# Weighting k on VectorE in its copy out of PSUM, moving the state decay to VectorE, and reordering v and the gates' rows

### What does this kernel compute?

```python
h = pe[x]                                    # 8 sequences, embedding of 128
h = h + mlstm(layernorm(h))                  # 256 inner channels, 8 heads of 32, conv of 4 taps
h = h + experts(layernorm(h))                # 8 experts, the best 2 per token

# inside mlstm, per head, chunk by chunk (C, n, m carried from chunk to chunk)
m_new = maximum(g + m, a.max(-1))
kbar  = k * exp(a - m_new)                   # a weight per token
C_new = exp(g + m - m_new) * C + kbar.T @ v  # a decay per head
n_new = exp(g + m - m_new) * n + kbar.sum(-2)
Smat  = (q @ k.T) * scale * exp(logD - m_comb)
num   = (q * scale * exp(vecB + m - m_comb)) @ C + Smat @ v
h     = num / (maximum(abs(den), exp(-m_comb)) + eps)
```

### What does the change do?

- k is multiplied by its weight as VectorE copies it out of PSUM (two passes); ScalarE's plain copy of k and GpSimd's weighting of v are gone, and the state update multiplies the weighted k with the plain v.
- The decay of the state is a fifth row of factors, turned into columns with the other four; it is no longer broadcast through DRAM. VectorE decays the state, in place of GpSimd.
- TensorE projects the second half of v and gates before the first scores, and turns the gates before the attention of the first sequence. ScalarE and VectorE take v, gates and exponentials in an order to match, and VectorE computes the gates' rows before the first head sums; the normalisation of older rows comes after them.
- The order "heads normalised, then taps" at the end of a step and the start of the next one is as it was.

```diff
+            def weigh_k(st):
+                wait(dve, cols_kept, 1, st, 1)
+                for j in range(2):
+                    wait(dve, k_T, 2, st, j + 1)
+                    wait(dve, update_out, G, st.prev, G)
+                    V.tensor_tensor(k_tm[:, 2 * j:2 * j + 2, :].rearrange("p b (h e) -> p (b h) e", h=NH), PJ[j][:, :].rearrange("p (r e) -> p r e", e=DH),
+                                    cols[st.g][:, 3, j * GH // 2:(j + 1) * GH // 2].unsqueeze(2).broadcast_to([P, GH // 2, DH]), ALU.mult).then_inc(k_tm_kept, 1)
+
+            def decay_state(st):
+                wait(dve, state_kept, G, st.prev, G)
+                V.tensor_tensor(state_d[...], state[st.g][...],
+                                cols[st.g][:, 4, :].unsqueeze(2).broadcast_to([P, GH, E1]), ALU.mult).then_inc(state_decayed, 1)
...
 # TensorE, attend: the state update
                     last = T.matmul(u[:, k * HPK * E1:(k + 1) * HPK * E1], k_tm[:, b, k * P:(k + 1) * P],
-                                    v_w[:, at:at + HPK, :].rearrange("p h e -> p (h e)"), start=True, stop=True)
+                                    own_blocks(v1[st.g])[:, b * KT + k], start=True, stop=True)
...
 # TensorE, slot
                 if pv.exists:
                     project_down(pv, False)
+                if not is_last(st):
+                    project_vg(nx, (2, 3))
                 score(st, 0)
                 if ppp.exists:
                     rank(ppp)
-                if not is_last(st):
-                    project_vg(nx, (2, 3))
                 score(st, 1)
+                if not is_last(st):
+                    turn_gates(nx)
                 attend(st, 0)
-                if not is_last(st):
-                    turn_gates(nx)
...
 # VectorE, slot
                     gate_output(pv)
+                weigh_k(st)
+                if not is_last(st):
+                    bias_gates(nx, (0, 1))
                 if ppp.exists:
                     choose(ppp)
-                if not is_last(st):
-                    bias_gates(nx, (0, 1))
+                decay_state(st)
                 if pv.exists:
                     add_residual(pv)
-                weigh_scores(st, range(0, 4))
+                if not is_last(st):
+                    bias_gates(nx, (2, 3))
+                weigh_scores(st, range(0, 2))
+                if not is_last(st):
+                    sigmoid_gates(nx)
+                weigh_scores(st, range(2, 4))
                 if ppp.exists:
                     place_rows(ppp)
-                if not is_last(st):
-                    bias_gates(nx, (2, 3))
-                    sigmoid_gates(nx)
                 weigh_scores(st, range(4, 8))
+                if not is_last(st):
+                    gate_rows(nx)
+                sum_heads(st, 0)
                 if pp.exists:
                     normalise_rows(pp)
-                sum_heads(st, 0)
-                if not is_last(st):
-                    gate_rows(nx)
...
 # ScalarE
-                A.activation(row_stab[:, L:RW], row_stab[:, L - 1:L], ACT.Exp, bias=m_carry[st.g][:, 0:1]).then_inc(row_factors, 1)
+                A.activation(row_f[:, 4, :], row_stab[:, L - 1:L].broadcast_to([GH, L]), ACT.Exp, bias=m_carry[st.g][:, 0:1]).then_inc(row_factors, 1)
...
-        MID = 2
-        LATE = 4
+        MID = 3
+        LATE = 5
...
-                keep_k_tm(st)
+                if not is_last(st):
+                    keep_v(nx, (0, 1))
                 exp_weights(st, range(EARLY if started else 0, MID))
-                if not is_last(st):
-                    keep_v(nx, (0, 1))
-                exp_weights(st, range(MID, LATE))
                 if not is_last(st):
                     keep_v(nx, (2, 3))
                     exp_gates(nx)
+                exp_weights(st, range(MID, LATE))
+                if not is_last(st):
+                    log_gates(nx)
                 if ppp.exists:
                     exp_top(ppp)
                 exp_weights(st, range(LATE, NH))
-                if not is_last(st):
-                    log_gates(nx)
...
 # GpSimd, slot
-                    weigh_v(st.next)
                     mask(st.next)
-                    decay_state(st.next)
```

More of the change, by code:

```diff
@@ L95, in build @@
     GH = G * NH
-    RW = L + 1
     VT = 10
@@ L124, in build @@
     table_po = nc.dram_tensor("table_po", (VOCAB, PO), F32, kind="Internal").ap()
-    stab_dram = nc.dram_tensor("stab_dram", (2, GH * RW), F32, kind="Internal").ap()
+    stab_dram = nc.dram_tensor("stab_dram", (2, GH * L), F32, kind="Internal").ap()
     with ExitStack() as ctx:
@@ L182, in mix @@
                 return mixer_ctx.enter_context(nc.sbuf_tensor(name, shape, dt))
-            decay = [mix(f"decay{g}", [P, GH, RW]) for g in range(2)]
+            decay = [mix(f"decay{g}", [P, GH, L]) for g in range(2)]
             y = mix("y", [P, KT, GT])
@@ L211, in build @@
             v1 = [mix(f"v1{g}", [P, G, KT, HPK, HPK, E1]) for g in range(2)]
-            v_w = mix("v_w", [P, GH, E1])
             gates = mix("gates", [P, G, 2, NH])
@@ L222, in build @@
             m_carry = [mix(f"m_carry{g}", [GH, 1]) for g in range(2)]
-            row_f = mix("row_f", [GH, 4, L])
-            row_stab = mix("row_stab", [GH, RW])
-            cols = [mix(f"cols{g}", [P, 4, GH]) for g in range(2)]
+            row_f = mix("row_f", [GH, 5, L])
+            row_stab = mix("row_stab", [GH, L])
+            cols = [mix(f"cols{g}", [P, 5, GH]) for g in range(2)]
             state = [mix(f"state{g}", [P, G, NH, E1]) for g in range(2)]
@@ L345, in build @@
         masked = sem("masked")
-        v_weighted = sem("v_weighted")
         state_decayed = sem("state_decayed")
@@ L489, in stabilisers @@
             def stabilisers(st):
-                wait_apart(sp, (pe_in, 16), (row_factors, 4 * st.n + 4))
+                wait_apart(sp, (pe_in, 16), (row_steps, 5 * st.n + 5))
                 wait_dma(sp, decay_in, st.before)
-                sp.dma_start(stab_dram[st.g].rearrange("(r w) -> r w", w=RW), row_stab[:, :]).then_inc(stab_out[st.g], 16)
+                sp.dma_start(stab_dram[st.g].rearrange("(r w) -> r w", w=L), row_stab[:, :]).then_inc(stab_out[st.g], 16)
                 wait_dma(sp, stab_out, st)
@@ L718, in turn_factors @@
                         wait(pe_, xn_T_kept, 1, st.prev.prev.prev, 1)
-                for j in range(4):
+                for j in range(5):
                     last = T.transpose(SC[3][:, j * GH:(j + 1) * GH], row_f[:, j, :], ident[0:GH, 0:GH])
@@ L746, in attend @@
                     wait(pe_, k_tm_kept, 2, st, 2)
-                    wait(pe_, v_weighted, 1, st, 1)
                 if b >= 2:
@@ L750, in attend @@
                 for k in range(KT):
-                    at = b * NH + k * HPK
                     last = T.matmul(u[:, k * HPK * E1:(k + 1) * HPK * E1], k_tm[:, b, k * P:(k + 1) * P],
-                                    v_w[:, at:at + HPK, :].rearrange("p h e -> p (h e)"), start=True, stop=True)
+                                    own_blocks(v1[st.g])[:, b * KT + k], start=True, stop=True)
                 last.then_inc(update_out, 1)
@@ L801, in slot @@
                     rank(ppp)
-                if not is_last(st):
-                    project_vg(nx, (2, 3))
                 score(st, 1)
-                attend(st, 0)
                 if not is_last(st):
                     turn_gates(nx)
+                attend(st, 0)
                 if pp.exists:
@@ L956, in bias_gates @@
                     V.tensor_tensor(gates[:, b, :, :], OX[b % 2][:, INNER:INNER + 2 * NH].rearrange("p (j h) -> p j h", j=2), gbias[:, b, :, :], ALU.add).then_inc(gates_biased, 1)
+            def weigh_k(st):
[7 more added lines that the diff above has]
+                wait(dve, state_kept, G, st.prev, G)
+                V.tensor_tensor(state_d[:, :, :, :].rearrange("p b h e -> p (b h) e"), state[st.g][:, :, :, :].rearrange("p b h e -> p (b h) e"),
+                                cols[st.g][:, 4, :].unsqueeze(2).broadcast_to([P, GH, E1]), ALU.mult).then_inc(state_decayed, 1)
             def add_residual(st):
@@ L994, in gate_rows @@
                 wait_dma(dve, stab_out, st.prev)
-                V.tensor_tensor(row_stab[:, 0:L], row_b[:, :], row_m[:, :], ALU.subtract).then_inc(row_steps, 1)
+                V.tensor_tensor(row_stab[:, :], row_b[:, :], row_m[:, :], ALU.subtract).then_inc(row_steps, 1)
             def keep_factors(st):
@@ L1000, in keep_factors @@
                 wait(dve, cols_T, 1, st, 1)
-                wait(dve, v_weighted, 1, st.before, 1)
-                V.tensor_copy(cols[st.g][:, :, :], SC[3][:, 0:4 * GH].rearrange("p (j r) -> p j r", j=4)).then_inc(cols_kept, 1)
+                wait(dve, k_tm_kept, 2, st.before, 2)
+                V.tensor_copy(cols[st.g][:, :, :], SC[3][:, 0:5 * GH].rearrange("p (j r) -> p j r", j=5)).then_inc(cols_kept, 1)
             def sum_heads(st, b):
@@ L1130, in slot @@
                     gate_output(pv)
```

(29 more changed lines are left out.)

### What did one profiled run look like?

The page is one execution under the profiler, slowest core; times in us unless marked ns, Lnnn a source line. Parts: engine busy times, 40 slices in busy tenths (PEclk is TensorE's granted clock), DMA queues, the critical chain, the costliest instruction groups (busy, mean ns, idle before and its releaser), DMA issues. The chain is left out here.

```text
span 2039.1 us, 36528 instructions
## 1 busy us (share of the span) xinstructions
PE 1548.6 (76%) x10339; PEld 1232.2 (60%) x10339; DVE 1313.8 (64%) x3980; ACT 867.4 (43%) x2126; POOL 1074.2 (53%) x1009
## 2 busy tenths in 40 slices
PE   2598988888888878888888888888539998886000
PEld 1476767666777766776776676776527776654000
DVE  4367788777777778777887877877653333544222
ACT  1545544445554444554444555444215554442000
POOL 1334565565655556565555656556440004776776
PEclk8799999888898989999998988889859999998555
DMA  3432333323223322322232322233133335665333
GB/s 95 149 100 96 99 97 102 108 84 96 97 87 99 120 84 86 98 96 94 95 114 84 100 93 91 90 106 103 49 102 131 132 133 177 212 206 168 102 105 86
DMA packets 128041, 222.47 MB, mean 109 GB/s; under 512 B 20895, under 2 KB 84677, under 8 KB 123845
## 3 DMA queue, kind: packets, MB, share of 16 engines
q1 hardware_dynamic: 85509, 124.45, 18.1%
q0 software_dynamic: 30912, 76.07, 13.2%
q10 hardware_dynamic: 11520, 20.98, 2.7%
HBM read 160.82 MB, written 60.61 MB: 109 GB/s over the span
## 5 line engine op out<-in xcount | busy, mean ns | idle before, releaser
L1653 POOL DMA_INDIRECT expert_rows<-slot_out,slot_idx x256 | 245.5, 959 | 276.4 <-issue 274.3
L728 PE MATMUL bank<-v,decay 128*128 128x132 f32 x2048 | 313.7, 301 | 89.5 <-DVE decay L979 89.5
L728 PEld LDWEIGHTS bank<-v,decay 128*128 128x128 f32 x2048 | 278.1, 208 | 100.9 <-DVE decay L979 95.7
L1420 ACT ACTIVATE decay<-decay,cols 128x128 f32<-128x128 f32 x1024 | 311.5, 391 | 1.0 <-POOL decay L1582 1.0
L1594 POOL DMA_INDIRECT slot_in<-xn,slot_i x256 | 252.4, 986 | 95.8 <-issue 77.0
L1601 POOL TENSOR_TENSOR v_w<-v,cols 128x1056 f32<-128x1056 f32 x32 | 63.5, 1986 | 392.0 <-DVE cols L1002 380.6
L979 DVE TENSOR_TENSOR decay<-bank,decay 128x512 f32<-128x512 f32 x256 | 168.1, 688 | 65.3 <-ACT decay L1420 54.6
L674 PE MATMUL bank<-wvg,xm 128*128 128x272 f32 x512 | 171.8, 491 | 49.8 <-ACT xm L1393 48.3
L866 PE MATMUL bank<-tile_xT,w_now 128*128 128x512 f32 x320 | 157.1, 614 | 31.4 <-DVE tile_xT L1265 31.3
L1582 POOL TENSOR_SCALAR_AFFINE_SELECT decay<-decay 128x2048 f32<-128x2048 f32 x64 | 149.4, 2353 | 40.3 <-DMA decay<-stab_dram 40.3
L674 PEld LDWEIGHTS bank<-wvg,xm 128*128 128x128 f32 x512 | 114.4, 235 | 85.1 <-ACT xm L1393 38.2
(11 more groups left out here) (187 smaller groups left out, 2982.5 us busy)
## 6 DMA issues: line engine op xcount, KB each, us to landing
decay<-stab_dram SPq DMA_DIRECT2D x32, 2064.0 KB, 8.3
tile_rows<-slot_in SPq DMA_DIRECT2D x80, 256.0 KB, 2.6
slot_out<-tile_out ACTq DMA_DIRECT2D x80, 256.0 KB, 2.0
h<-h_sb SPq DMA_DIRECT2D x32, 256.0 KB, 2.2
h_again<-h SPq DMA_DIRECT2D x32, 256.0 KB
out<-out_rows SPq DMA_DIRECT2D x32, 256.0 KB, 2.7
slot_in<-xn,slot_i POOLq DMA_INDIRECT x256
expert_rows<-slot_out,slot_idx POOLq DMA_INDIRECT x256
```

What stands on the lines that cost most here:

```text
L728: last = T.matmul(o[:, k * HPK * E1:(k + 1) * HPK * E1], decay[st.g][:, b * NH + k * HPK + r, 0:L], v1[st.g][:, b, k, r, :, :].rearrange(" ...
L1420: last = A.activation(e, e, ACT.Exp, bias=cols[st.g][:, 0, b * NH + h:b * NH + h + 1])
L1653: Q.indirect_dma_start(out=expert_rows[st.g][:, j, :], out_offset=None, in_=slot_out[0:rows, :], in_offset=bass.IndirectOffsetOnAxis(ap=sl ...
```

### What were the times without the change?

| what | value |
|---|---|
| time, median of 3 runs | 2045.13 us (2042.15 to 2046.14) |
| the profiled execution's own time | 2040.83 us |
| span of its profile | 2039.1 us |
| granted TensorE clock, mean | 0.879 |
| TensorE matmul busy | 1548.6 us (76%) |
| VectorE busy | 1313.8 us (64%) |
| GpSimd busy | 1074.2 us (53%) |
| ScalarE busy | 867.4 us (43%) |

### What did the forecast say?

TensorE was taken to carry the most work, about 37 us of each 43.5 us mixer step. Gains summed to about 4.3 us over 31 overlapped steps, 133 us, giving 1915 us, 8 in 10 between 1860 and 1985.

### What happened to the run time?

Slower: a run takes 0.78% more time than it did.

The changed kernel takes 2056.56 us (median of 20 runs, 2045.57 to 2066.79) against 2040.61 us for the kernel before (20 runs, 2031.14 to 2048.11): ratio 1.0078, 95% interval 1.006 to 1.0095. It is slower, by 16 us, or about 0.5 us for each of the 31 overlapped steps. The profiled execution has a span of 2058.7 us at a mean granted clock of 0.873; TensorE is busy 1576.1 us, VectorE 1316.2, GpSimd 953.9, ScalarE 839.7.

A forecast was written before the change was run, and what follows sets the result against it.

The forecast's parts named there:

- its account of TensorE's idle time: In the mixer steps, TensorE idles mainly for three waits, together 137 us in the 1000 us window, 6.0 per step.
- the three waits of the kernel before: TensorE's waits on the weighted scores (63.8 us), on the convolution (45.2) and on the activated x (28.1).
- VectorE's normalisation and taps start 3 to 4 us earlier: At head normalisation and convolution: freed of GpSimd's decay and v weighting, with an earlier mask, both start 3 to 4 us earlier.
- The forecast 3 us: Gates' rows put before the head sums start the broadcast into the decay matrices about 3 us sooner, so the mask ends sooner.
- That also removes the wait on the activated x, 3.2 us a step together: On TensorE, the earlier normalisation and taps remove the waits on the convolution and on x: about 3.2 us a step.
- The three new passes on VectorE cost 2.6 us a step and are mostly hidden: VectorE gains two 0.69 us passes and one of 1.2, mostly hidden where it idles for v and the down projection.
- The exponentials end 0.7 us sooner: ScalarE, without its k copy and with v's second half earlier, ends exponentials about 0.7 us sooner, shortening the weighted-scores wait.
- The strongest way to the other side: Scores queue behind v's second half; if one VectorE chain sets the step, 1.5 us more, about 2090 us; slower: 0.09.
- Fewer pauses lift the clock, 0.5 us a step: On TensorE, fewer pauses lift the granted clock, 0.57 in the stretch after them; 0.5 us a step allowed.

### Why was the prediction wrong?

The main cause of the measured outcome: the change moved VectorE's normalisation of the router's rows (1.1 us of work) behind the gates' rows and the first head sums, while TensorE still asks for those rows right after the first sequence's attention, ahead of three more. TensorE stood 65.1 us in 1000 us for them, 2.8 us a step, where it had stood 0.8 us in 1000. With these rows computed first and all else of the change kept, the kernel took 1962.76 us, ratio 0.9618 to the kernel before instead of 1.0078; with TensorE asking for them one sequence later instead, 1981.72 us; and with only this normalisation moved in the kernel before, to behind the first head sums and the gates' rows, 2245.08 us.

The step of the prediction that failed is its account of TensorE's idle time: it let the three waits of the kernel before shrink and put at nothing what VectorE's new order makes late. That term measured 2.8 us a step for the router's rows alone, and 1.6 us more in new or longer waits on the second scores (25.1 us in 1000) and the head sums (13.7).

Point by point:

- *VectorE's normalisation and taps start 3 to 4 us earlier, since GpSimd no longer decays the state or weights v, and the mask comes sooner.* Right in its mechanism, too large in size. The normalisation fell from 2.55 to 1.23 us, the first addition from 1.68 to 0.18, and TensorE's wait on the convolution from 45.2 to 1.9 us in 1000. But the normalisation starts no earlier (3.5 us after the step's first transposes in both kernels, in the mean); it ends earlier, and the taps begin 6.0 us after those transposes in place of 8.4, so 2.4 us earlier. Both causes were needed: with the two operations moved to VectorE and no order changed, the mask still stretched an instruction on the denominators to 1904 ns (192 in the changed kernel), and the wait on the convolution stayed at 31.1 us. The broadcast's write to DRAM was issued 15.3 us ahead of the next step's first transposes, against 7.1 before, in the mean. The forecast 3 us fit the kernel with the router's rows computed first, where the lead is 10.2 us; in the changed kernel the stop lies in the lead too, and the gates' rows come 1.1 us sooner. The Trainium skill says in "SBUF — State Buffer", under "Who interferes with whom", that VectorE and GpSimd share one pair of ports as "an exclusive lock"; the trace agrees: in the changed kernel an instruction on 4 elements that began beside the mask at 678.99 us ended at 680.93, as the mask ended at 680.91. What I left out is that an earlier mask meets other VectorE work: this instruction went from 170 to 1123 ns in the mean. TensorE's wait on the head sums rose from 2.0 to 13.7 us; that the mask did it is not shown, for with the rows first the instruction is back at 170 ns and the wait is 24.7 us.
- *That also removes the wait on the activated x, 3.2 us a step together.* Half wrong. The wait on x grew from 28.1 to 37.8 us. With the convolution early, ScalarE's own chain ends last: copy of k, exponentials of the first head, a table load of 1.28 us, the activation. The waits on the convolution and on x together gave about 1.5 us a step, not 3.2 (73.3 to 39.7 us, over 23 steps each).
- *The three new passes on VectorE cost 2.6 us a step and are mostly hidden.* Right in cost, 2 x 0.68 and 1.25 us; how much of it is hidden no run isolates, but with the two operations moved to VectorE and no order changed, the kernel took 2021.66 us, ratio 0.9918.
- *The exponentials end 0.7 us sooner, which shortens the wait on the weighted scores.* The wait fell further than I said, from 63.8 to 0.4 us, and by the order: it was 0.8 us with the order alone changed, and 66.5 with ScalarE's copy of k gone and the old order. But 25.1 us came back one stage earlier: the second scores need the banks of the first, and VectorE now computes the gates between two weightings. With the order alone changed this wait was 27.4 us.
- *The strongest way to the other side: score weighting, gates' rows and head sums as one VectorE chain, 2090 us.* Here the missing term should have been found. The chain was named, and then treated as a question of VectorE's total work. What counts is who waits at its end: the rows for the router, which the diff shows moving from ahead of it to behind it. I never asked which TensorE instruction needs them and where that stands in its queue. In the kernel before, that wait was 0.8 us in 1000, and so it stood in none of the rows I relied on. The 2090 us were nearer to the measured 2056.56 than the forecast, but they were priced at 1.5 us a step without this wait, so that nearness is luck.
- *Fewer pauses lift the clock, 0.5 us a step.* Wrong: a pause was traded for a pause. The granted clock between 400 and 1400 us stayed at 0.91, and a product took 145.0 ns in the mean against 144.2. With the router's rows computed first it took 142.4, some 0.7 us a step less than in the changed kernel.

The sum was sized too high as well (its three terms, 3.2, 0.7 and 0.5 us, add up to 4.4 and not 4.3 us a step). With the stop removed the kernel gains 75 us (2.4 us a step), not 133: the wait on x stays, and waits on the second scores (26.6 us in 1000) and on the head sums (24.7) are new.

### What carries over to other kernels?

When an operation is moved back in one engine's fixed order, find each consumer of its result and where that consumer stands in its own engine's order; a small operation that comes some 5 us later than it could (717.6 in place of 712.4 us here) stops an engine whose queue holds unrelated ready work behind it. The list of waits of the kernel before cannot show this, since a result that comes just in time leaves no wait (0.8 us in 1000 here). Where the one result has slack on both sides, either move repairs it: the producer forward (ratio 0.9618 here) or the consumer back (0.9745).

### What did the runs show that I had not expected?

- Nearly the same move of 1.1 us of work, to behind the first head sums and then the gates' rows, cost 207 us in the kernel before, 6.7 us a step, with a direct wait of 3.7. The mask then ran beside two instructions on the denominators and stretched them from 347 and 333 ns to 1900 and 1921; the waits on the head normalisation and on the convolution grew by 1.1 and 0.9 us a step, and a product took 148.9 ns in the mean against 144.2. In the changed kernel, undoing it gained 4.6% (0.9618 / 1.0078 = 0.954).
- The parts do not add: moving the two operations to VectorE gives 0.8% in the old order and 5.4% in the new one. The new order alone is a loss (1.065); with the router's rows computed first, it is a gain on top of those moves (0.9618 against 0.9918).
- Moving GpSimd's mask earlier chooses another instruction to stretch: 1123 ns for 4 elements of a row in the changed kernel, and 1827 and 1918 ns for the denominators with the order alone changed. Not all of VectorE's work beside the mask is stretched: four instructions of the layer norm's statistics took 0.87 us beside it (677.60 to 678.47 us) and 281 ns each in the mean in both kernels.
